# A pre-LN decoder layer: both attentions in one pipeline with float32 q and k in 32-row strips, in place of bfloat16 parts stacked in DRAM

### Which function is being tuned?

```python
def attn(x, Wq, Wk, Wv):                      # self attention, rotary positions
    q, k, v = heads(x @ Wq.T), heads(x @ Wk.T), heads(x @ Wv.T)
    q = q * cos + rotate_half(q) * sin
    k = k * cos + rotate_half(k) * sin
    return softmax(q @ k.T * 8 ** -0.5) @ v
def xattn(q_in, ctx, Wq, bq, Wk, bk, Wv, bv, Wo, bo):
    Q, K, V = heads(q_in @ Wq.T + bq), heads(ctx @ Wk.T + bk), heads(ctx @ Wv.T + bv)
    return (softmax(Q @ K.T * 8 ** -0.5) @ V) @ Wo.T + bo
def ffn(x, router_w, expert_weights):         # 8 experts of 128x128, the top 2 weighted
    probs = softmax(x @ router_w.T); top2, idx = top_k(probs, 2)
    w = top2 / (sum(top2) + 1e-6)
    return sum over the two of ((x @ expert_weights[idx]) + top2) * w
x = x + attn(layernorm(x), ...)
x = x + xattn(layernorm(x), ctx_1024, ...)
x = x + ffn(layernorm(x), ...)
```

### Which lines change?

The parts, their stacking in DRAM and the DMA of the maxima go. q and k stay in float32, transposed, with the 16 heads as four strips of 32 rows, each strip holding four heads (8 channels each). DMA copies q and k into zeroed buffers (`qblock`, `kblock`) so that each head's rows stand in a column block of their own. One float32 matmul of 32 rows by 512 columns then gives the scores of four heads, and four such matmuls, at row positions 0, 32, 64 and 96 of the array, those of a batch. The maxima are taken off by 16 bfloat16 matmuls of 32 rows by 128 columns (`pick` times the transposed maxima) which add into the same PSUM banks. One exponential covers eight heads (128x1024).

The 32 batches of both attentions are one sequence of steps. The projections (`self_x`, `cross_q`, `context_kv` and so on), the layer norms, the routing and the experts are hung on to these steps by the table `AFTER`, each engine doing its share of that work at the end of the step. Two single PSUM banks serve as a ring for scores, self projections and half of the experts, and two pairs of banks as a ring for the transposed scores and the rest. The layer norm uses the aggregating instruction. The experts' products with the gates are written out, four by ScalarE and four by VectorE, GpSimd adds halves, and TensorE sums the four remaining ones by four matmuls with the identity.

```diff
-        qst = sb("qst", [128, 2, HALF, TW], BF16)
-        kst = sb("kst", [128, 2, 2, HALF, TW], BF16)
+        qblock = sb("qblock", [128, 2, I, TW])
+        kblock = sb("kblock", [128, 2, I, TW])
...
+BEFORE = (("self_x", 0), ("self_k", 0), ("self_q", 0), ("self_x", 1), ("self_k", 1), ("self_q", 1))
+AFTER = {
+    0: (("xh", SELF, 2),),
+    1: (("self_x", 2),),
+    2: (("self_k", 2),),
+    3: (("self_q", 2),),
...
+    8: (("cross_x", 0),),
+    9: (("cross_q", 0),),
+    10: (("context_x", 0), ("moments", CROSS, 1)),
+    11: (("context_kv", 0), ("xh", CROSS, 1)),
...
+    32: (("xh", FFN, 2), ("route", 0)),
+    33: (("ffn_x", 2),),
+    34: (("logits", 2), ("expert", 0)),
...
+    41: (("expert", 7), ("combine", 4), ("route", 1)),
+} | {34 + b: (("expert", b), ("combine", b - 3)) for b in range(8, B)} | {
+    34 + b: (("combine", b - 3),) for b in range(B, B + 3)}
...
+            def load_block(into, whole, arrived, g):
+                for i in range(I):
+                    sp.dma_start(into[i:128:I, g % 2, i, :], whole[i:128:I, tokens(g)]).then_inc(arrived[g % 2], 16)
...
-                    for p in range(4 * u, 4 * u + 4):
-                        last = pe.matmul(ps01[:, a, N * (p % 4):N * (p % 4) + N], qst[0:ROWS, q, p, own], kst[0:ROWS, q, a, p, own],
-                                         start=True, stop=True)
-                    last.then_inc(S[ph, "s_ps"], 1)
+            def scores(u, r):
...
+                pe.matmul(single("scores", u, r)[:, :], qt[ph][rows(r), own(u)], kblock[rows(r), ring, :, cols],
+                          start=True, stop=True, tile_position=(32 * r, 0)).then_inc(single_full, 1)
+            def shifted(u, half):
...
+                for bank in range(2):
+                    r = 2 * (1 - half) + bank
+                    pe.matmul(ps[:, bank], kt[ph][rows(r), own(u)], qblock[rows(r), ring, :, cols], start=True, stop=False,
+                              tile_position=(32 * r, 0))
...
+                for i in range(I):
+                    for bank in range(2):
+                        r = 2 * (1 - half) + bank
+                        last = pe.matmul(ps[:, bank, N * i:N * i + N], pick[rows(r), i, :], shift_t[u % 2][rows(r), :],
+                                         start=False, stop=(i == I - 1), tile_position=(32 * r, 0))
+                last.then_inc(pair_full, 1)
...
+            def step(t):
+                if live(t + 2):
+                    scores(t + 2, 0)
+                    scores(t + 2, 1)
+                if live(t):
+                    shifted(t, 0)
...
+                if live(t + 2):
+                    scores(t + 2, 2)
+                    scores(t + 2, 3)
+                if live(t):
+                    shifted(t, 1)
+                if live(t - 1):
+                    weigh(t - 1)
...
+                for work in AFTER.get(t, ()):
+                    extra(*work)
...
+                elif kind == "expert":
...
+                    pe.matmul(single(kind, g, 0)[:, :], xt_all[:, g, :], experts_s[:, 0:4, :].rearrange("h e o -> h (e o)"),
+                              start=True, stop=True).then_inc(single_full, 1)
+                    pe.matmul(pair(kind, g)[:, 0], xt_all[:, g, :], experts_s[:, 4:8, :].rearrange("h e o -> h (e o)"),
+                              start=True, stop=True).then_inc(pair_full, 1)
+                elif kind == "combine":
...
+                    for j in range(GB):
+                        last = pe.matmul(ps[:, 0:C], ident_s, half_sum[g % 3][:, j, :], start=(j == 0), stop=(j == GB - 1))
+                    last.then_inc(f_total, 1)
...
+            def maxima(u, r):
+                ps = single("scores", u, r)
...
+                nc.vector.tensor_reduce(smax[u % 2][:, I * r:I * r + I], ps[:, :].rearrange("n (i m) -> n i m", i=I), AX.X,
+                                        ALU.max).then_inc(single_free, 1)
```

More of the change, by code:

```diff
@@ L20 @@
 HALF = H // 2
-TERMS = 6
-ROWS = TERMS * 2 * D
-DEPTH = ROWS + 4
+EPS = 1e-5
 SELF, CONTEXT, CROSS, FFN = "self", "context", "cross", "ffn"
[L25 to L54, removed]
+STAGE = {SELF: 0, CROSS: 1, FFN: 2}
@@ new lines, with ring_places, extra @@
+XH_DVE = [(SELF, 0), (SELF, 1), (FFN, 3)]
+def ring_places():
+    single, pair = {}, {}
+    def extra(work):
+        kind, n = work[0], work[-1]
+        for k in range(SINGLES.get(kind, 0)):
+            single[kind, n, k] = len(single)
+        for k in range(PAIRS.get(kind, 0)):
+            pair[kind, n] = len(pair)
+    for work in BEFORE:
+        extra(work)
+    for t in range(FIRST, LAST + 1):
+        for half in range(2):
+            if 0 <= t + 2 < U:
+                for r in range(2 * half, 2 * half + 2):
+                    single["scores", t + 2, r] = len(single)
+            if 0 <= t < U:
+                pair["shifted", t, half] = len(pair)
+        for work in AFTER.get(t, ()):
+            extra(work)
+    return single, pair
@@ L139, in build @@
[L139 to L151, removed]
@@ L164, in build @@
[L164 to L173, removed]
+        prod = [sb(f"prod{q}", [128, E, C]) for q in range(3)]
@@ L175, in need @@
+        self_hid, att_ps, att_sb, y_ps, cross_hid = (sem(n) for n in ("self_hid", "att_ps", "att_sb", "y_ps", "cross_hid"))
+        f_shifted, f_exp, f_link, f_gate, f_bias, f_half, f_total, f_result, f_out = (
+            sem(f"ffn_{n}") for n in ("shifted", "exp", "link", "gate", "bias", "half", "total", "result", "out"))
         def need(eng, s, value):
-            if not (isinstance(value, int) and value <= 0):
+            if value > 0:
                 eng.wait_ge(s, value)
[L180 to L218, removed]
+        def unit(u):
+            return (SELF, u) if u < B else (CROSS, u - B)
+        def live(u):
+            return 0 <= u < U
+        def crossing(u):
+            return B <= u < U
@@ L220, in batches, with group, tokens, own @@
         def batches(ap):
             return ap.rearrange("p (b n) -> p b n", b=GB)
-        def part_of(o, n, g):
-            return part[o][:, n, bass.ds(g.count(TW), TW)]
+        def group(t, g):
+            return t[:, GB * g:GB * (g + 1), :]
+        def tokens(g):
+            return slice(TW * g, TW * (g + 1))
+        def own(u):
+            b = u % B
+            return slice(N * b, N * b + N)
+        def in_block(u):
+            b = u % B
+            return (b // GB) % 2, slice(N * (b % GB), N * (b % GB) + N)
@@ new lines, in rows, with wait_xh, normalise @@
+        def rows(r):
+            return slice(32 * r, 32 * r + 32)
+        def wait_xh(eng, stage, g):
+            mine = [k for k in XH_DVE if k == (stage, g)]
+            if mine:
+                eng.wait_ge(xh_dve, XH_DVE.index((stage, g)) + 1)
+            else:
+                before = [k for k in XH_DVE if (STAGE[k[0]], k[1]) < (STAGE[stage], g)]
+                eng.wait_ge(xh_pool, NG * STAGE[stage] + g + 1 - len(before))
+        def normalise(eng, op, stage, g, signal):
+            k = NG * STAGE[stage] + g
+            eng.wait_ge(rstd_done, k + 1)
+            if k >= 2:
+                kind, before = ("self_x", "cross_x", "ffn_x")[(k - 2) // NG], (k - 2) % NG
+                eng.wait_ge(pair_full, pair_at[kind, before] + 1)
+            for j in range(GB):
+                b = GB * g + j
+                last = op(xh[k % 2][:, j, :], hid[:, b, :], moments[:, b, 0:1], rstd[:, b:b + 1], ALU.subtract, ALU.mult)
+            last.then_inc(signal, 1)
@@ new lines, in _ @@
+            for g in range(NG):
+                before = GB * (g + 2) + 3
+                sp.wait_ge(pair_free, pair_at["cross_q", g] + 1)
+                sp.wait_ge(pair_full, pair_at["shifted", before, 1] + 1)
+                load_block(qblock, qt[CROSS], qblock_in, g)
+                sp.wait_ge(pair_free, pair_at["context_kv", g] + 1)
+                sp.wait_ge(single_full, single_at["scores", before, 3] + 1)
+                load_block(kblock, kt[CROSS], kblock_in, g)
+            for b in range(0, B, 2):
+                sp.wait_ge(f_result, b + 2)
+                sp.dma_start(out[b:b + 2].rearrange("b n c -> n b c"), hid[:, b:b + 2, :]).then_inc(f_out, 16)
@@ L330, in _, with single @@
+            sp.wait_ge(f_out, 16 * (B // 2))
         @block.tensor
         def _(pe):
-            pe.wait_ge(const_in, 16)
-            pe.wait_ge(self_weights_in, 16 * 3)
-            for n, (src, order) in enumerate(((0, order_s), (0, rotate_s), (1, order_s), (1, rotate_s), (2, ident_s))):
-                last = pe.matmul(ps01[:, n // 4, 128 * (n % 4):128 * (n % 4) + 128], raw[:, src, :], order, start=True, stop=True)
-            last.then_inc(w_ps, 1)
-            pe.wait_ge(w_sb, 1)
-            def prepare_weights():
+            def single(*fill):
+                at = single_at[fill]
+                need(pe, single_free, at - 1)
+                return ps_single[at % 2]
@@ new lines, in pair, with turn, turn_xh @@
+            def pair(*fill):
+                at = pair_at[fill]
```

(185 more changed lines are left out.)

1041 lines of the change are left out of this document (369 added, 672 removed).

### What does the profiler show before the change?

One profiled execution on the slowest core, in us unless ns is written; L12 is line 12 of the kernel. 1 busy time (PEld: TensorE's weight loads), 2 busy tenths in 40 slices (PEclk: granted clock), 3 DMA queues, 4 the chain that ended last, 5 costly groups with the idle time before them and its releaser, 6 DMA issues.

```text
span 279.2 us, 7450 instructions
## 1 busy us (share of the span) xinstructions
PE 227.6 (82%) x2520; PEld 159.0 (57%) x2520; DVE 201.5 (72%) x510; ACT 133.4 (48%) x316; POOL 120.6 (43%) x270
## 2 busy tenths in 40 slices
PE   0597697959999989996627899999999866778991
PEld 0444365637777766763304677787877556445550
DVE  7779746676588868847767548888886572897884
ACT  1114445623566656683350356767777631034340
POOL 5297555872243423435332224234324430066664
PEclk9999599975799999999955569999999995799999
DMA  7902499905756557104065855445400000001111
GB/s 202 273 14 93 143 294 276 336 0 117 185 146 183 152 130 187 61 5 116 0 189 150 210 135 155 106 92 116 117 6 5 2 1 0 0 0 39 41 38 38
DMA packets 47328, 30.39 MB, mean 109 GB/s; under 512 B 3246, under 2 KB 46776, under 8 KB 47288
## 3 DMA queue, kind: packets, MB, share of 16 engines
q1 hardware_dynamic: 45216, 28.92, 38.7%
q10 hardware_dynamic: 2080, 1.05, 1.4%
HBM read 16.00 MB, written 13.63 MB: 106 GB/s over the span
## 4 chain that ended last, share of the span: by engine, by line
PE 56%; DMA 13%; DVE 12%; issue 7%; ACT 5%; POOL 4%; SPq 1%; DVEq 1%; POOLq 0%; ACTq 0%
PE ps L420 11%; PE ps L433 11%; PE ps L409 10%; DMA qst<-shift_t 8%; PE ps L536 7%; PE ps L458 4%; PE ps L375 3%; DMA raw<-in_L_attn_Wv 2%; PE ps L450 2%; PE ps L376 2%; DVE acc L887 2%; POOL part L938 2%; PE ps L477 2%; DMA qst<-scratch 2%; DVE xh L707 1%
## 5 line engine op out<-in xcount | busy, mean ns | idle before, releaser
L751 DVE TENSOR_REDUCE smax<-ps 128x4 f32<-128x512 f32 x128 | 82.3, 686 | 27.3 <-PE ps L409 24.6
L602 ACT ACTIVATE probs<-ps 128x512 f32<-128x512 f32 x128 | 68.9, 588 | 13.9 <-PE ps L420 13.8
L409 PE MATMUL ps<-kst,qst 96*128 96x128 bf16 x512 | 46.8, 241 | 8.9 <-DMA qst<-scratch 5.4
L409 PEld LDWEIGHTS ps<-kst,qst 96*128 96x128 bf16 x512 | 33.4, 107 | 24.4 <-issue 19.0
L420 PE MATMUL ps<-qst,kst 100*128 100x128 bf16 x512 | 43.4, 231 | 4.0 <-DMA qst<-shift_t 3.8
L433 PE MATMUL ps<-probs,vpad 128*32 128x128 f32 x1024 | 42.9, 287 | 0.0
L420 PEld LDWEIGHTS ps<-qst,kst 100*128 100x128 bf16 x512 | 33.4, 103 | 8.2 <-DMA qst<-shift_t 5.8
L536 PE MATMUL ps<-experts_s,xe 128*128 128x384 f32 (+1 forms) x96 | 32.0, 482 | 5.8 <-DVE acc L887 4.0
L969 POOL TENSOR_TENSOR shift<-smax,zeros 128x16 bf16<-128x16 f32 x32 | 7.1, 221 | 65.8 <-DVE smax L751 65.8
L433 PEld LDWEIGHTS ps<-probs,vpad 128*32 128x32 f32 x1024 | 25.2, 112 | 8.7 <-issue 5.2
L536 PEld LDWEIGHTS ps<-experts_s,xe 128*128 128x128 f32 x96 | 18.1, 200 | 19.4 <-issue 7.5
(11 more groups left out here) (121 smaller groups left out, 351.4 us busy)
## 6 DMA issues: line engine op xcount, KB each, us to landing
scratch<-part SPq DMA_DIRECT2D x16, 384.0 KB, 3.2
qst<-scratch SPq DMA_DIRECT2D x16, 384.0 KB, 4.2
kst<-scratch SPq DMA_DIRECT2D x32, 192.0 KB, 4.3
scratch<-part SPq DMA_DIRECT2D x16, 256.0 KB, 3.3
scratch<-part SPq DMA_DIRECT2D x16, 128.0 KB, 3.0
out<-hid SPq DMA_DIRECT2D x4, 256.0 KB, 2.3
hid<-in_x ACTq DMA_DIRECT2D x1, 768.0 KB, 7.1
experts_s<-in_L_ffn_expert_weights SPq DMA_DIRECT2D x1, 512.0 KB, 7.4
```

What stands on the lines that cost most here:

```text
L409: last = pe.matmul(ps01[:, a, N * (p % 4):N * (p % 4) + N], qst[0:ROWS, q, p, own], kst[0:ROWS, q, a, p, own], start=True, stop=True)
L602: nc.scalar.activation(probs[b.slot(2)][:, u, a, :, :].rearrange("m p n -> m (p n)"), ps23[:, a, :], ACT.Exp, scale=D ** -0.5).then_inc(S[ ...
L751: nc.vector.tensor_reduce(smax[b.slot(2)][:, a, 4 * u:4 * u + 4], ps01[:, a, :].rearrange("n (p m) -> n p m", p=4), AX.X, ALU.max).then_in ...
```

### What were the times without the change?

| what | value |
|---|---|
| time, median of 3 runs (lowest to highest) | 279.96 us (278.77 to 280.94) |
| span of the profiled execution | 279.2 us |
| granted TensorE clock, mean | 0.894 |
| PE busy | 227.6 us, 82% of the span |
| PEld (weight load, beside PE) busy | 159.0 us, 57% |
| DVE busy | 201.5 us, 72% |
| ACT busy | 133.4 us, 48% |
| POOL busy | 120.6 us, 43% |
| chain that ended last, by engine | PE 56%, DMA 13%, DVE 12%, issue 7%, ACT 5%, POOL 4% |
| DMA moved | 30.39 MB, 47328 packets |

### What did the forecast say?

TensorE was taken to bound the attention steps; first scores 31, filling 5, steps 147, projections 20, drain 8, experts 42 and last store 3 summed to 256 us, range 228 to 288 at 8 in 10.

### Faster or slower?

Slower: a run takes 17.5% more time than it did.

The changed kernel took 329.1 us (median of 4 runs, 325.47 to 329.52) beside 279.46 us for the kernel before: a ratio of 1.175, 95% interval 1.167 to 1.182. It is slower, and outside the range of 228 to 288 us.

A forecast was written before the change was run, and what follows sets the result against it.

The forecast's parts named there:

- filling: Between the first scores and the full run of attention steps: claimed to take 5 us.
- 32 steps: Both attentions of the changed kernel: all batches' self and cross steps, claimed to take 147 us on TensorE.
- the sum of 256 us: Whole kernel: 31 + 5 + 147 + 20 + 8 + 42 + 3 us, from start to last store.
- First scores at 31 us: Start of the kernel: with two groups projected ahead and no stacks, first scores estimated at 31 us, against 56.92 before.
- Row strips overlap at least as well as column quarters: Score products in attention steps: strips assumed to overlap like the values' quarters, making scores and transposed scores about 2.2 us.
- the forecast's strongest way to a slower kernel: Attention steps: float32 passes limit strip overlap to about 1.6, step 6.4 us, kernel near 315 us; slower overall given 0.26.
- A step of 4.4 us, or 4.8 in cross attention: TensorE per batch: scores 2.2 us, picks 0.4, values 1.3, transposes 0.5; cross adds its output product.
- The 22.8 us that it read between the two attentions: Kernel before: time claimed from last values of self attention to first cross scores, 124.78 to 147.62 us.
- Projections hung on to the steps, 30 us of which 20 count: Projections during the attention steps: claimed to hold TensorE some 30 us, of which 20 were added to the total.
- the drain with routing: Between the last attention step and the first experts: claimed to take 8 us.
- the experts: End of the kernel: 16 batches at 2.6 us, about 42 us, plus 3 us for the last store.

### Why was the prediction wrong?

The main cause: TensorE was the busiest engine and set the length of the attention steps before, and the change put more on it, 292.2 us of busy time in place of 227.6. A step of self attention (one batch of the sequence, with nothing hung on to it) went from 3.68 us on TensorE to 4.80, one of cross attention from 4.07 to 5.63, and all the projections now stand in line with the steps. From the first scores to the last values the attentions took 234.8 us in place of 165.8, which swallowed the 31 us won ahead of the first scores. With the strips in bfloat16, which left four products at 0.24 us in place of 0.97 and a step at 3.33 us, 34 of the 50 us went away; no other single edit took away as much.

The step of the forecast that failed is the price of that stretch. It put filling, 32 steps and the projections at 5 + 147 + 20 = 172 us; from the first scores to the end of the last step (258.8 us) they took 232.7, and these 61 us are most of the 71 by which the sum of 256 us fell short of the span of 327.

- **First scores at 31 us: right.** They came at 26.05 us, against 56.92 before. The trip through DRAM and the waits for DMA are gone as forecast.
- **Row strips overlap at least as well as column quarters: right.** Four float32 products of 512 columns, each on its own 32 rows of the array, take 0.97 us where one takes 0.86, 3.5 fold (the values' products, in four column quarters, were reckoned at 2.6 fold). The Trainium skill, page "TensorE: Matmul & The Clock Gate", part 3 on packing small matmuls, gives 3.07 fold for four row tiles; here it was more. So the forecast's strongest way to a slower kernel, strips that overlap no more than 1.6 fold and a step of 6.4 us, was not what happened; that its 315 us come near is chance.
- **A step of 4.4 us, or 4.8 in cross attention: too short, by 17 us over 32 steps.** The sum reckoned 2.2 us for the eight float32 products of a batch, though 6.9 us one behind another and the 2.6 fold it read from the values give 2.7; they took 2.53 (0.97 and 1.56), since the second half waits for a PSUM bank that VectorE is still reading. The 16 matmuls that take off the maxima took 0.65 us for 0.4, the values 1.01 for 1.3. With maxima over half of the keys the step fell to 4.27 us, and the kernel to 306.2 us. The Trainium skill, page "TensorEngine Tiling (Array Packing)", section "PSUM Bottleneck", says that packing speeds TensorE up but not the emptying of PSUM; this trace agrees (1.56 us against 0.97 where no bank is waited for). A cross step has 0.83 us more for the output product, half of it for a bias added by a matmul of one row, and was reckoned at 0.4 more.
- **The step of before was never priced beside it.** The forecast gave 147 us for 32 steps after, but asked nowhere what a step cost TensorE before: 3.68 us, bound by the same engine. Beside it 4.4 us was already a loss: the 172 us forecast for the attentions are more than the 165.8 that they took before, and the forecast's gain hung on the ends of the kernel alone. The 22.8 us that it read between the two attentions of the kernel before are also too many: the last values of self attention end at 128.57 us, 19.1 us ahead of the first cross scores; no term of the sum uses them.
- **Projections hung on to the steps, 30 us of which 20 count: they took 39.6 us, and all counted.** Read at the full clock: two groups of self projections at 5.4 us, four of the cross stage at 6.5, two of routing at 1.4. TensorE has hardly a gap in a step for them to fill (0.15 us in a bare one). Four times 4.28 us went to the context projection, which without its bias rows takes 1.95; without those rows here and at the output the kernel took 304.9 us.
- **Waits and clock inside the steps: 18 us, not in the sum at all** (222.1 us from 36.7 to 258.8, less 164.4 for 19 bare steps of 4.80 and 13 of 5.63, and 39.6 for the projections; the last two steps, which make no scores, were shorter, so 18 is the least). TensorE waited 8.6 us for GpSimd's split of the maxima, up to 3.5 us at once, behind normalisations of another stage. With those on VectorE the kernel took 319.0 us.
- **Ends: 21 us more than forecast.** Filling (from the first scores to the first full step) took 10.6 us, not 5, at half clock for most of it; the drain with routing (from the end of the last step to the first experts) 15.6, not 8; the experts 52.5 us with the last store, not 45, among it a second routing that holds TensorE up for 2.1 us. A batch of experts was right at 2.61 us, 0.89 of it for the combining matmuls: with one of the four left in, the kernel took 320.9 us. Most of the drain's excess stands at the first routing: its 22 short instructions on VectorE, up to 267.69 us, stand ahead of the attention of the last batch, for which TensorE's next product waits 5.7 us (the timeline of all engines in the changed kernel):

```profile
267.47 0.22 DVE L733 TENSOR_REDUCE gbias<-g_r 128x8 f32<-128x64 f32 x1
...
267.89 0.29 DVE L787 TENSOR_TENSOR att<-ps_y,rsum 128x128 f32<-128x128 f32 x1
268.29 0.76 PE L544 MATMUL ps_y<-brow,ones_row 1*128 1x128 f32 x2 [5.71 <-issue]
```

The terms add up: 256, less 5 for the earlier first scores, and 6 for filling, 17 for the steps, 20 for the projections, 18 for waits and clock, 8 for the drain and 7 for the experts make 327, the span measured. The 18 are what is left over, so the sum closes by construction.

Half clock as such does not explain the difference: 65 us of the changed kernel's trace and 61 us of the one before are at 1.2 GHz. But it makes single edits look larger. Without the bias rows, with short maxima, and with the normalisations moved, the kernel gained 24, 23 and 10 us, and all three together 43; the stretches at half clock shrank in each run, and that the same ones were counted more than once is the likely reason, not a shown one. With all three the kernel was still at 286.3 us, a ratio of 1.025 to the one before. What the float32 strips would give with a longer ring of banks was not tried.

### What carries over to other kernels?

Price the bottleneck engine's own step in both kernels, instruction start to instruction start, before counting what a change removes elsewhere. A product of one pass over 96 rows stacked with bfloat16 parts can be cheaper than float32 passes, even when these overlap 3.5 fold in strips (2.0 us against 3.2 us a batch here, with the subtraction of the maxima, 0.6 of the 3.2 a wait for a PSUM bank). Work moved into another stage is only hidden if the engine it lands on has idle time there: a bias or a projection hung on to TensorE's steps cost its full length here. And a chain of short instructions that stands ahead of a result another engine needs makes that engine wait (5.7 us here).

### What was not expected of the hardware?

- A matmul of one row and 128 columns took 0.41 us, about twice a float32 product of 128 rows (0.22 to 0.25 us), and the full product next to it took 0.41 us as well. The Trainium skill, page "TensorEngine Tiling (Array Packing)", section "Key Properties", says that a change of tiling mode drains the engine; whether a single row counts as such a change, no run here shows.
- At the end of two of the four projections with such rows (near 124 and 155 us) TensorE fell to 1.2 GHz, although it was busy without a gap; without the rows it kept 2.4 GHz there. With the maxima over half of the keys it kept 2.4 GHz too, rows and all, and with all normalisations on VectorE it fell at the second of the two only, so what brought it down there stays open. It also fell in waits of 3.5 us (near 97 us) and 5.7 us (near 264 us).
- With the strips in bfloat16 TensorE waited longer (17.0 us for the split of the maxima against 8.6), and 86 us of 291.5 were at half clock against 65 of 326.8.
